# Two bidirectional Mamba layers: output, norm, turn and next input in one stage, and norms shared between VectorE and ScalarE

### Which function is being tuned?

```python
def _layernorm(x, axis=-1, eps=1e-05):
    m = jnp.mean(x, axis=axis, keepdims=True)
    v = jnp.var(x, axis=axis, keepdims=True)
    return (x - m) / jnp.sqrt(v + eps)
...
        def _bimamba(u, i, p):
            xz = u @ p['in_proj_w'][i].T
            x, z = jnp.split(xz, 2, axis=-1)
            yf = _one_dir(x, ...)
            yb = _one_dir(x[:, ::-1], ...)[:, ::-1]
            y = (yf + yb) * jax.nn.silu(z)
            return y @ p['out_proj_w'][i].T

        def _enc_layer(a, t, i, p):
            ao = _bimamba(a, i, p)
            a_out = a + layer_norm(ao, p['ln_w'][i, 0], p['ln_b'][i, 0])
...
    h = _L0_tok_ref(x, L0_tok_W, L0_tok_b)
    h = h + _L0_attn_ref(_layernorm(h, axis=-1), ...)
    h = h + _L0_ffn_ref(_layernorm(h, axis=-1), ...)
    h = h + _L1_attn_ref(_layernorm(h, axis=-1), ...)
...
    h = h + _L3_ffn_ref(_layernorm(h, axis=-1), ...)
    return h
```

### What does the change do?

One class holds the tiles and weights of both layers, and the weights of layer 0 are loaded during the first `normalise`, those of layer 1 during the output stage of layer 0. The stages output, `layer_norm`, `turn` and layer 1's input become `bimamba_output`; AT goes. In layer 0 the residual is carried on in XT (channel-major): XT gets the offset from ScalarE and the turned, scaled norm from VectorE; H collects the normalised input and both offsets in layer 0's input stage, and each layer's scaled norm at its output stage. GpSimd has no part in these stages any more. In `normalise` odd tiles are scaled by ScalarE, the evictions are split, and TensorE runs transposes of no use (10 or 26) while it waits. In `layer_norm` with a residual the first quarter is done as before, and the rest centred by ScalarE.

```diff
 def normalise(nc, name, H, XT, ident, XN=None, eps=1e-5, known=None, preload=None):
...
                 link(nc.vector.reciprocal(rstd[:, :], rstd[:, :]))
-                for t in range(TILES):
+                nc.vector.scalar_tensor_tensor(shift[:, :], mean[:, :], -1.0, rstd[:, :], ALU.mult,
+                                               ALU.mult).then_inc(shift_ready, 1)
+                for t in range(0, TILES, 2):
                     nc.vector.tensor_scalar(xn[:, t, :], H[:, t, :], mean[:, t:t + 1], rstd[:, t:t + 1],
-                                            ALU.subtract, ALU.mult).then_inc(xn_ready, 1)
+                                            ALU.subtract, ALU.mult).then_inc(even_ready, 1)
+                for g in (0, 1):
+                    dve.wait_ge(turned_ready, g + 1)
+                    nc.vector.tensor_copy(XT[:, g * GROUP:(g + 1) * GROUP], turned[:, g, :])
...
-                for g in range(GROUPS):
+                act.wait_ge(shift_ready, 1)
+                for t in range(1, TILES, 2):
+                    nc.scalar.activation(xn[:, t, :], H[:, t, :], ACT.Identity, bias=shift[:, t:t + 1],
+                                         scale=rstd[:, t:t + 1]).then_inc(odd_ready, 1)
+                for g in (2, 3):
                     act.wait_ge(turned_ready, g + 1)
                     nc.scalar.activation(XT[:, g * GROUP:(g + 1) * GROUP], turned[:, g, :], ACT.Copy)
...
+                keep_warm(pe, turned[:, 3, 0:P], ident, 10 if known else 26)
                 for g in range(GROUPS):
                     for t in range(GT):
-                        pe.wait_ge(xn_ready, g * GT + t + 1)
+                        pe.wait_ge((even_ready, odd_ready)[t % 2], (g * GT + t) // 2 + 1)
                         mm = pe.transpose(turned[:, g, t * P:(t + 1) * P], xn[:, g * GT + t, :], ident[:, :])
                     mm.then_inc(turned_ready, 1)
...
 def layer_norm(nc, name, Y, N, C, GB, eps, H=None):
...
                 if H is not None:
-                    for t in range(N):
+                    for t in range(NT):
                         v.scalar_tensor_tensor(Y[:, t, :], Y[:, t, :], mean[:, t:t + 1], GB[:, 0, :],
-                                               ALU.subtract, ALU.mult).then_inc(centred, 1)
+                                               ALU.subtract, ALU.mult).then_inc(first_centred, 1)
...
+                    v.scalar_tensor_tensor(shift[:, :], mean[:, :], -1.0, rstd[:, :], ALU.mult,
+                                           ALU.mult).then_inc(rstd_ready, 1)
                     dve.wait_ge(beta_added, 1)
-                    for t in range(N):
-                        dve.wait_ge(centred, t + 1)
+                    for t in range(NT):
+                        dve.wait_ge(first_centred, t + 1)
                         v.scalar_tensor_tensor(H[:, t, :], Y[:, t, :], rstd[:, t:t + 1], H[:, t, :], ALU.mult, ALU.add)
+
+                    def scale(g):
+                        s = slice(g * NT, (g + 1) * NT)
+                        dve.wait_ge(centred, g * NT)
+                        v.tensor_tensor(Y[:, s, :], Y[:, s, :], row(0, NT), ALU.mult).then_inc(scaled, 1)
+
+                    def add(g):
+                        s = slice(g * NT, (g + 1) * NT)
+                        dve.wait_ge(scaled, g)
+                        v.tensor_tensor(H[:, s, :], H[:, s, :], Y[:, s, :], ALU.add)
...
+                act.wait_ge(rstd_ready, 1)
+                for t in range(0 if H is None else NT, N):
+                    nc.scalar.activation(Y[:, t, :], Y[:, t, :], ACT.Identity, bias=shift[:, t:t + 1],
+                                         scale=rstd[:, t:t + 1]).then_inc(centred, 1)
...
-def turn(nc, name, X, XT, ident):
...
+def bimamba_input(nc, name, H, XT, XN, tiles, x_kept):
...
+                pe.wait_ge(tiles.in_loaded[0], 16)
+                for n in range(4):
+                    c, th = n // 2, n % 2
+                    for g in range(2):
+                        mm = pe.matmul(pp[n][:, g * GROUP:(g + 1) * GROUP], WI[:, c, :],
+                                       XT[:, th * HALF + g * GROUP:th * HALF + (g + 1) * GROUP],
+                                       start=True, stop=True)
+                    mm.then_inc(made, 1)
...
+                for n in (0, 1, 2):
+                    act.wait_ge(made, n + 1)
+                    nc.scalar.activation(XI[:, n // 2, n % 2 * HALF:(n % 2 + 1) * HALF], pp[n][:, :], ACT.Copy)
...
+                v.tensor_tensor(H[:, :, :], H[:, :, :], XN[:, :, :], ALU.add).then_inc(betas_made, 1)
+                dve.wait_ge(betas_made, 2)
+                v.tensor_tensor(H[:, :, :], H[:, :, :], betas[:, :].unsqueeze(1).broadcast_to([P, TILES, P]), ALU.add)
+                dve.wait_ge(made, 4)
+                v.tensor_copy(XI[:, 1, HALF:T], pp[3][:, :])
...
+def bimamba_output(nc, name, H, XT, ident, tiles, layer, x_kept):
...
+                if more:
+                    tiles.load_in(sp, 1)
+                    tiles.load_params(sp, 1)
+                    sp.wait_ge(x_made, GROUPS)
+                    sp.dma_start(x_kept, XT[:, :]).then_inc(tiles.x_stored[1], 16)
...
+                def measure(i):
+                    dve.wait_ge(out_made, i // 2 * 2 + 2)
+                    for t in (2 * i, 2 * i + 1):
+                        last = v.bn_stats(stats[:, t, :], po[:, t, :])
+                    return last
+
+                for i in range(STEPS + 1):
+                    if i < STEPS:
+                        gate(i)
+                    if i:
+                        read(i - 1)
+                    if i >= 4:
+                        measure(i - 4)
+                measure(STEPS - 3)
+                measure(STEPS - 2)
+                link(measure(STEPS - 1))
+                moments(nc, link, m, TILES, P, 1e-6).then_inc(var_ready, 1)
...
+                def scale(g):
+                    dve.wait_ge(centred, (g + 1) * GT)
+                    v.tensor_tensor(AO[:, group(g), :], AO[:, group(g), :], gamma, ALU.mult).then_inc(scaled, 1)
+
+                def add(g):
+                    dve.wait_ge(scaled, g + 1)
+                    v.tensor_tensor(H[:, group(g), :], H[:, group(g), :], AO[:, group(g), :], ALU.add)
+
+                if more:
+                    dve.wait_ge(beta_added, GROUPS)
+                    for g in range(GROUPS):
+                        dve.wait_ge(centred_turned, g + 1)
+                        v.scalar_tensor_tensor(XT[:, columns(g)], free[g], GC[:, 0:1], XT[:, columns(g)], ALU.mult,
+                                               ALU.add).then_inc(x_made, 1)
+                scale(0)
+                for g in range(GROUPS):
+                    if g + 1 < GROUPS:
+                        scale(g + 1)
+                    add(g)
...
+                def turn_centred(g):
+                    for t in range(GT):
+                        pe.wait_ge(centred, g * GT + t + 1)
+                        mm = pe.transpose(free[g][:, t * P:(t + 1) * P], AO[:, g * GT + t, :], ident[:, :])
+                    mm.then_inc(centred_turned, 1)
+
+                def input_products(g):
+                    pe.wait_ge(x_made, g + 1)
+                    for c in range(2):
...
+                        pe.matmul(landing(g, c), WI[:, c, :], XT[:, columns(g)], start=True, stop=True).then_inc(in_made, 1)
+
+                if more:
...
+                    for g in range(3):
+                        turn_centred(g)
+                        if g:
+                            input_products(g - 1)
+                    turn_centred(3)
+                    input_products(2)
+                    input_products(3)
...
+                if more:
+                    for g in range(GROUPS):
+                        a.activation(XT[:, columns(g)], XT[:, columns(g)], ACT.Identity,
+                                     bias=GC[:, 1:2]).then_inc(beta_added, 1)
...
+                for t in range(TILES):
+                    a.activation(AO[:, t, :], po[:, t, :], ACT.Identity, bias=shift[:, t:t + 1],
+                                 scale=rstd[:, t:t + 1]).then_inc(centred, 1)
+                if more:
+                    for g in range(GROUPS):
+                        for c in range(2):
+                            act.wait_ge(in_made, 2 * g + c + 1)
+                            a.activation(XI[:, c, columns(g)], landing(g, c), ACT.Copy)
...
-                    def _(pool):
-                        if layer:
-                            nc.gpsimd.tensor_tensor(H[:, :, :], H[:, :, :], AT[:, :, :], ALU.add)
...
-                layer_norm(nc, f"{name}{layer}l", AO, TILES, P, GB, 1e-6, H if layer else AT)
-            if layer == 0:
-                turn(nc, f"{name}{layer}t", AT, XT, ident)
...
-                normalise(nc, "t0n", H, XT, ident, AT, known=m)
+                normalise(nc, "t0n", H, XT, ident, XN, known=m, preload=tiles.preload)
```

(187 more changed lines are left out.)

200 lines of the change are left out of this document (51 added, 149 removed).

### What does the profiler show before the change?

The page is one execution under the profiler, slowest core; times in us unless marked ns, Lnnn a source line. Parts: engine busy times, 40 slices in busy tenths (PEclk is TensorE's granted clock), DMA queues, the critical chain, the costliest instruction groups (busy, mean ns, idle before and its releaser), DMA issues. The chain is left out here.

```text
span 2945.9 us, 33608 instructions
## 1 busy us (share of the span) xinstructions
PE 2342.4 (80%) x11260; PEld 1615.2 (55%) x11262; DVE 2191.1 (74%) x3384; ACT 1405.5 (48%) x2646; POOL 1098.2 (37%) x593
## 2 busy tenths in 40 slices
PE   0777777667777559998779787799997589889598
PEld 0355455345355446665458375577775467633465
DVE  5699798599799765555664856688886768869566
ACT  2665775477577212222433533477774257530322
POOL 2199298069479411111144153100001310037276
PEclk9799799779889869999899898899998789989799
DMA  4122132023113116564000000211210012000021
GB/s 132 66 101 86 47 113 88 32 93 108 66 58 115 42 36 143 140 141 90 28 12 18 0 0 5 81 65 66 73 63 7 23 66 70 21 15 15 26 79 68
DMA packets 50916, 183.98 MB, mean 62 GB/s; under 512 B 11636, under 2 KB 24776, under 8 KB 33736
## 3 DMA queue, kind: packets, MB, share of 16 engines
q1 hardware_dynamic: 50248, 180.98, 19.7%
q0 software_dynamic: 512, 1.05, 0.1%
HBM read 177.55 MB, written 4.46 MB: 62 GB/s over the span
## 5 line engine op out<-in xcount | busy, mean ns | idle before, releaser
L512 ACT ACTIVATE m1x_R<-m1x_ph,m1s_W 128x512 f32<-128x512 f32 x256 | 176.2, 689 | 106.6 <-PE m1x_ph L329 105.9
L551 DVE TENSOR_TENSOR m1x_HS<-m1x_R,m1x_HS 128x512 fp32r<-128x512 f32 x256 | 175.7, 691 | 61.8 <-ACT m1x_HS L519 57.5
L1360 POOL TENSOR_TENSOR t2x_KM<-t2x_KT,t_HM 128x2048 f32<-128x2048 f32 x8 | 28.8, 3603 | 416.7 <-ACT t2x_KT L1433 398.8
L846 DVE TENSOR_TENSOR m0x_T<-m0x_S,m0x_pb 128x512 f32<-128x512 f32 x128 | 88.1, 688 | 128.4 <-PE m0x_pb L329 121.9
L1717 POOL TENSOR_TENSOR t3xs_QH<-t3xs_HS,t3xa_Q 128x512 f32<-128x512 f32 x64 | 81.0, 1266 | 274.8 <-DVE t3xs_HS L1701 274.8
L832 ACT ACTIVATE m0x_S<-m0x_pa 128x512 f32<-128x512 f32 x128 | 76.5, 598 | 214.0 <-PE m0x_pa L329 214.0
L2262 POOL TENSOR_TENSOR t0x1bs_HC<-t0x1bs_HS,t0x1b_CB 128x2048 f32<-128x2048 f32 (+1 forms) x33 | 144.8, 4406 | 22.3 <-DVE t0x1bs_HS L2242 21.6
L2262 POOL TENSOR_TENSOR t0x1fs_HC<-t0x1fs_HS,t0x1f_CB 128x2048 f32<-128x2048 f32 (+1 forms) x33 | 144.6, 4400 | 22.5 <-DVE t0x1fs_HS L2242 22.5
L2262 POOL TENSOR_TENSOR t0x0bs_HC<-t0x0bs_HS,t0x0b_CB 128x2048 f32<-128x2048 f32 (+1 forms) x33 | 144.8, 4406 | 21.8 <-DVE t0x0bs_HS L2242 21.3
L2262 POOL TENSOR_TENSOR t0x0fs_HC<-t0x0fs_HS,t0x0f_CB 128x2048 f32<-128x2048 f32 (+1 forms) x33 | 144.5, 4400 | 22.2 <-DVE t0x0fs_HS L2242 22.2
L811 PE MATMUL m0x_acc<-m0x_HF,m0s_W 128*128 128x512 f32 x256 | 131.8, 596 | 5.5 <-DVE m0x_HF L855 5.5
(11 more groups left out here) (953 smaller groups left out, 7351.6 us busy)
## 6 DMA issues: line engine op xcount, KB each, us to landing
m0x_GS<-m_gate_rows SPq DMA_DIRECT2D x64, 512.0 KB, 6.6
t0x0f_CB<-t0x0f_c_rows SPq DMA_DIRECT2D x16, 1024.0 KB, 4.6
t0x0b_CB<-t0x0b_c_rows SPq DMA_DIRECT2D x16, 1024.0 KB, 4.7
t0x1f_CB<-t0x1f_c_rows SPq DMA_DIRECT2D x16, 1024.0 KB, 4.7
t0x1b_CB<-t0x1b_c_rows SPq DMA_DIRECT2D x16, 1024.0 KB, 4.7
m1x_GS<-m_gate_rows SPq DMA_DIRECT2D x16, 1024.0 KB, 4.8
m1s_W<-in_L_w SPq DMA_DIRECT2D x16, 514.0 KB, 3.6
m2x_GS<-m_gate_rows SPq DMA_DIRECT2D x8, 1024.0 KB, 4.7
```

What stands on the lines that cost most here:

```text
L512: a.activation(R[:, s % 4, :], ph[s % 4][:, :], ACT.Relu, bias=W[:, e % RAW, weights.cut + c:weights.cut + c + 1]).then_inc(relu_ready, 1)
L551: v.tensor_tensor(HS[:, s % 4, 1, :], R[:, s % 4, :], HS[:, s % 4, 0, :].bitcast(F32), ALU.subtract).then_inc(low_made, 1)
L846: v.tensor_tensor(T2[:, s % 2, :], S[:, s % 2, :], pb[s % 2][:, :], ALU.mult).then_inc(t_ready, 1)
```

### How fast was the old version?

| | |
|---|---|
| time, median of 3 runs | 2938.51 us (2936.28 to 2939.05) |
| the profiled execution | 2947.63 us, its span 2945.9 us |
| TensorE (PE) busy | 2342.4 us, 80% |
| VectorE (DVE) busy | 2191.1 us, 74% |
| ScalarE (ACT) busy | 1405.5 us, 48% |
| GpSimd (POOL) busy | 1098.2 us, 37% |
| mean granted clock of TensorE | 0.909 |

### What was expected?

The prediction took the stretch between the layers as bound by stage order, not by any engine; savings of 17 + 8 + 4.5 + 7 + 2.5 = 39 us gave 2900 us, range 2887 to 2915.

### Did it help?

Run time went down by 1.1%.

The kernel takes 2908.22 us (median of 4 runs, 2906.1 to 2912.43) against 2938.78 us before (median of 4 runs, 2936.28 to 2944.56): a ratio of 0.989, with a 95% interval of 0.9871 to 0.9909. That is 32 us by the ratio and 30.6 us by the medians. The profiled execution of after has a span of 2907.5 us.

The account below looks back on a forecast made before the run.

Parts of the forecast that it names:

- its five terms: Savings on the serial path: 17 us between the layers, 8 layer 1's output, 4.5 layer 0's input, 7 normalises, 2.5 layer norms.
- Between the layers, 17 of 35 us saved.: Last output tile of layer 0 to next scan: early weight and tile-by-tile work make 35 us 17 to 18.
- Layer 1's output, 8 us.: Layer 1's output stage: without GpSimd's addition to H and with the norm's two serial passes made one, 8 us saved.
- Layer 0's input, 4.5 us from an early weight and a warmer product.: Layer 0's input stage: weight loaded early (2.97 us of wait) and product starting warmer, 4.5 us saved.
- Norms, 0.9 us for each normalise and 1.3 us for each of two layer norms.: Eight normalises share VectorE passes with ScalarE and split evictions, 7 us together; two layer norms using the residual, 2.5 us.
- Little that could give it back.: Whole kernel: H's additions are hidden only in part, extra transposes run while TensorE waits; little seen to return the gain.
- The forecast's strongest way to slower: Expert stages: 26 extra transposes per normalise cost granted clock, 3% of some 1500 us, ending near 2945 us; slower 0.02.

### Why was the prediction right or wrong?

The time fell as forecast and lies in the range (2887 to 2915), 8 us above the 2900 us given: 39 us were forecast, 30.6 us came. The main cause is the merged stage between the layers and its counterpart in layer 1: with the layers' part of the change alone the kernel took 25.9 us less than before (interval 21 to 31), with the new norms alone 7.6 us less. That the sum came so near is in part luck: in the profiles its five terms gave 29.0 us, and a gain that it didn't have (1.6 and 2.7 us in the stretches behind two normalises, by a higher clock in their products) went against a loss that it didn't have (about 6 us, below).

- *Between the layers, 17 of 35 us saved.* Right in mechanism and nearly in size. From the first instruction of the output stage to the next scan it was 54.1 us before, 37.5 us in three kernels with the new stage (with the old norms, without the spare transposes, with the loads moved; 16.6 saved) and 40.5 us in the profiled execution of the changed kernel (13.7 saved). The difference is TensorE's clock: it ran at half rate (1.2 GHz, granted clock 0.50) at the start of that execution's stage (the first four gate products took 3.75 us against 1.97 before) and, after the wait for the moments, in the first input products, whose first four passes took 3.62 us against 1.88 us for a later four. With 28 spare transposes in that wait they took 1.89 us, and the stretch behind the projections 17.3 us instead of 19.7, the 17 to 18 us forecast. ScalarE's sixteen centring operations took 5.69 us, not 5.
- *Layer 1's output, 8 us.* Right: 39.5 us became 31.0 us in the changed kernel, 8.5 saved. In the kernel before, with GpSimd's addition to H moved elsewhere, the output stage fell from 24.2 to 20.1 us, and its first gate from 3.12 to 0.69 us. The Trainium skill, page "SBUF — State Buffer", section "SBUF: two separate sides", says that VectorE and GpSimd share one port pair under an exclusive lock, for which a VectorE operation with two SBUF inputs contends against a GpSimd operation that reads SBUF. The trace agrees: the gate, with two SBUF inputs, began beside the addition and ended 0.56 us behind its end.
- *Layer 0's input, 4.5 us from an early weight and a warmer product.* This step failed: together with the normalise ahead of it (another 0.9 us forecast) the stretch gained 1.0 us, no more than the same code varies (19.5 us before, 21.1 us in the kernel with the addition moved, as its product took 10.0 us and not 8.6). The early load did come early, but sixteen further loads were issued with it, the last until 75.4 us, while ScalarE was done at 73.9 us; so the stage ended late. The clock had fallen when the product began (granted 0.50 in its first 3.2 us), and it took 8.72 us against 8.60. With only the weight's load left in the normalise that stage ended 1.2 us sooner and the product took 7.11 us, but the additions to H then waited for their own loads, and the last eviction for them: 18.3 us for the stretch against 18.5.
- *Norms, 0.9 us for each normalise and 1.3 us for each of two layer norms.* Right for four of the seven later normalises (0.7 to 1.1 us each), too much for the other three (0.2 to 0.5): there TensorE's clock had fallen, and the 16 transposes took 3.69 us at 0.54 to 0.58 instead of 3.0 to 3.3 at 0.92 to 1.00. Together they saved 4.6 us. The two layer norms saved 0.6 us each; ScalarE's operation on 128 columns, which the forecast put at 0.3 us, took 0.39 (4.72 us for the twelve that such a norm gives it). And the gain hangs on the spare transposes, which the forecast took for mere filling: without them the kernel took 2917.9 us against 2908.2 (ratios to before of 0.9919 and 0.989, with intervals that overlap a little), no better than with the old norms (2914.8 us). They gain in the products behind a normalise: 7.10 us at full clock against 8.85 us for the second mixer's first 32 matmuls.
- *"Little that could give it back."* Wrong by about 6 us in the profile of the changed kernel: the second to fourth expert stages took 719.5 us against 715.4, and the two turns behind expert stages 10.0 us against 8.3. With the layers' part alone the expert stages took 716.1 us and the turns 9.2; with the new norms and no spare transposes 721.8 and 10.4 us. So in the expert stages it is the new norms that bring the loss. The forecast's strongest way to slower, that the spare transposes cost these stages granted clock, does not hold: the loss is there without them. Nor are these stages the 1500 us that it counted: all four took some 1015 us before. What is shown is that the second expert stage has a granted clock of 0.72 or 0.57 instead of 0.86 in its first 12 us, its first eight products taking 5.67 or 6.10 us against 3.81; why the clock falls sooner and longer there stays open.

The Trainium skill, page "TensorE: Matmul & The Clock Gate", section "Part 4: PE-mode transpose", says that full clock does not set in for transposes in transpose mode. The f32 transposes here behave otherwise: in a run of 26, fifteen took 417 or 418 ns and the last four 272 to 274 ns, at a granted clock of 0.50 and then 1.00, and the product behind them ran at 1.00. Whether they run in that mode no row tells.

### What carries over to other kernels?

Where stages of a few microseconds follow one another and no engine is full, count what each stage's end waits for, the queue that issues loads included, and merge stages so that the next one starts tile by tile: here that gave 25.9 of some 32 us. An engine brought in to share a short pass gained nothing by itself here, as the 5.7 us saved in the stages with a norm were lost in later ones; look first at what TensorE does in the wait, since work that keeps it busy there was worth more (2917.9 us without, 2908.2 us with), and see that this work reaches to the end of the wait: where it ended 2.2 us early, the clock fell in nine waits of eleven, and in none of seventeen others. Cut the profile by stage and compare several kernels before a difference of 2 to 4 us in one execution is explained: unchanged scans differed that much.

### What did the runs show of the hardware?

- The same code took 37.5 or 40.5 us in one stretch, by the granted clock: 1.00 or 0.50 in its first 2 to 4 us, and 0.70 or 0.50 in its first four input passes.
- Changing only the norms changed the granted clock some 22 us after the norm, in the first 12 us of an expert stage (0.72 or 0.57 instead of 0.86). The stage took 373.1 to 373.8 us in all five kernels that had the new norms and 371.3 to 371.4 us in the three others.
- The second mixer's first 32 matmuls took 7.14 us at a granted clock of 1.00 in all four kernels with spare transposes ahead of them, and 8.6 to 9.2 us at 0.78 to 0.83 in the four without.
- A VectorE gate that began 1.9 us after a GpSimd addition of 4.50 us took 3.12 us instead of 0.69, to 0.56 us behind the addition's end.
- In the first normalise a load cost the issuing queue 0.33 to 0.43 us (one 0.67), and 17 of them (67.59 to 75.44 us) were enough to hold the stage's end.
